# Finer ordering of a hybrid block's instruction streams: split norms and projection, three-deep buffers, split scales

**Trace summary.** One profiled execution on the slowest core, in us unless ns is written; L12 is line 12 of the kernel. 1 busy time (PEld: TensorE's weight loads), 2 busy tenths in 40 slices (PEclk: granted clock), 3 DMA queues, 4 the chain that ended last, 5 costly groups with the idle time before them and its releaser, 6 DMA issues.

```text
span 123.2 us, 1980 instructions; the slowest of 8 cores (121.3 to 123.2 us)
## 1 busy us (share of the span) xinstructions
PE 112.8 (92%) x588; PEld 84.1 (68%) x588; DVE 99.8 (81%) x291; ACT 70.7 (57%) x161; POOL 48.3 (39%) x78
## 2 busy tenths in 40 slices
PE   5997989999988997999999999969999998999991
PEld 2344376578666885769899877737675787898970
DVE  0424899899899999999999898785689999998621
ACT  4063339478769585375555958284769646554410
POOL 3050000799522352534465296363161433355100
PEclk9999999999999999999999999996899999999999
DMA  3899910000000000000000000000000000001111
GB/s 62 256 298 303 317 68 0 0 5 0 3 0 3 0 0 0 0 0 5 0 3 0 0 0 8 0 0 0 0 0 0 0 8 0 3 0 43 43 45 45
DMA packets 2315, 4.67 MB, mean 38 GB/s; under 512 B 256, under 2 KB 768, under 8 KB 2304
## 3 DMA queue, kind: packets, MB, share of 16 engines
q1 hardware_dynamic: 2304, 4.54, 12.0%
HBM read 4.02 MB, written 0.52 MB: 37 GB/s over the span
## 4 chain that ended last, share of the span: by engine, by line
PE 40%; DVE 20%; issue 14%; ACT 8%; DMA 8%; POOL 5%; SPq 2%; POOLq 0%; ACTq 0%; DVEq 0%
PE dn_ps L1439 14%; PE gu_ps L1407 9%; DMA wst<-in_w_gate_up_dram 8%; PE side_ps L1290 3%; PE h_ps L1423 3%; PE side_ps L1331 3%; POOL hq L325 3%; ACT wk L500 2%; DVE wst L802 2%; DVE wmax L781 2%; DVE h L910 2%; PE side_ps L1474 2%; DVE X L838 2%; PE side_ps L1483 1%; ACT L427 1%
## 5 line engine op out<-in xcount | busy, mean ns | idle before, releaser
L325 POOL TENSOR_TENSOR hq<-hk,hs 128x512 f32<-128x512 bf16 (+1 forms) x16 | 13.5, 852 | 16.8 <-DVE hk L764 16.8
L1407 PE MATMUL gu_ps<-wgu_hi,xT_hi 128*128 128x512 f32 (+1 forms) x48 | 16.2, 419 | 1.5 <-DVE xT_lo L892 1.5
L1439 PE MATMUL dn_ps<-wd_hi,hT_hi 128*128 128x256 f32 (+1 forms) x48 | 15.0, 312 | 0.4 <-DVE X L950 0.2
L528 ACT ACTIVATE silu<-gu_ps 128x256 f32<-128x256 f32 (+1 forms) x24 | 8.7, 364 | 10.4 <-PE gu_ps L1407 9.3
L1407 PE MATMUL gu_ps<-wgu_lo,xT_hi 128*128 128x512 f32 (+1 forms) x48 | 14.2, 376 | 0.0
L1407 PE MATMUL gu_ps<-wgu_hi,xT_lo 128*128 128x512 f32 (+1 forms) x48 | 14.1, 376 | 0.0
L299 POOL TENSOR_TENSOR wst<-wk,wscale 128x1024 f32<-128x1024 bf16 (+2 forms) x5 | 8.1, 1628 | 15.0 <-DVE wk L764 15.0
L1439 PE MATMUL dn_ps<-wd_lo,hT_hi 128*128 128x256 f32 (+1 forms) x48 | 13.4, 278 | 0.0
L1439 PE MATMUL dn_ps<-wd_hi,hT_lo 128*128 128x256 f32 (+1 forms) x48 | 13.3, 278 | 0.0
L314 POOL TENSOR_TENSOR xq<-xk,xs 128x256 f32<-128x256 bf16 x8 | 5.6, 697 | 18.6 <-DVE xk L764 18.6
L544 ACT ACTIVATE hT_hi<-h_ps 128x512 fp32r<-128x512 f32 (+1 forms) x16 | 7.6, 489 | 7.2 <-PE h_ps L1423 6.9
(11 more groups left out here) (124 smaller groups left out, 266.5 us busy)
## 6 DMA issues: line engine op xcount, KB each, us to landing
wst<-in_w_gate_up_dram SPq DMA_DIRECT2D x2, 512.0 KB, 9.0
wst<-in_w_down_dram SPq DMA_DIRECT2D x2, 352.0 KB, 10.2
X<-in_x_dram SPq DMA_DIRECT2D x2, 256.0 KB, 4.3
out_dram<-X SPq DMA_DIRECT2D x4, 128.0 KB, 1.9
wst<-in_w_gate_up_dram SPq DMA_DIRECT2D x1, 384.0 KB, 10.1
params<-in_small_dram SPq DMA_DIRECT2D x1, 275.0 KB, 5.6
wspT<-in_w_spin_t_dram SPq DMA_DIRECT2D x1, 256.0 KB, 4.8
wjT<-in_w_j_t_dram SPq DMA_DIRECT2D x1, 256.0 KB, 8.4
```

What stands on the lines that cost most here:

```text
L325: nc.gpsimd.tensor_tensor(blocks(hq[:, s, at]), blocks(hk[:, s, at].bitcast(BF16)), per_block(hs1[:, s, b0:b1], b1 - b0), ALU.mult).then_i ...
L528: nc.scalar.activation(silu[:, n % 2, at], G[j][:, 0:at.stop - at.start], ACT.Silu).then_inc(f_silu_done, 1)
L1407: last = nc.tensor.matmul(gu_ps[:, to], left[:, n % 2, c], right[:, c, to], start=(k == 0 and c == 0), stop=(k == 2 and c == C - 1))
L1439: last = nc.tensor.matmul(DN[:, 0:D], left[0:rows, n % 2, c], right[0:rows, c], start=(c == 0 and k == 0), stop=(c == FC - 1 and k == 2))
```

**Old kernel.**

- time, median of 2 runs: 125.02 us (124.82 to 125.23)
- the profiled execution's own time: 125.03 us
- its span on the slowest core (core 6): 123.2 us
- spans of the other cores: 121.3 to 122.9 us
- granted TensorE clock: 1.000 on cores 0 to 5, 0.986 on cores 6 and 7
- busy: TensorE: 112.8 us (92%)
- busy: VectorE: 99.8 us (81%)
- busy: ScalarE: 70.7 us (57%)
- busy: GpSimd: 48.3 us (39%)
- chain that ended last: PE 40%, DVE 20%, issue 14%, ACT 8%, DMA 8%, POOL 5%

**Task.**

```python
def layernorm(x): return (x - x.mean(-1)) / sqrt(x.var(-1) + 1e-5)

def attn_a(x):                      # x: 512 x 256 per core
    s = x @ W_spin.T + b_spin
    glob = mean(s, tokens) @ W_global.T
    scores = (s @ W_J.T) @ s.T / sqrt(256)
    return tanh(beta * (s + glob + softmax(scores) @ s))

def attn_b(x):                      # a scan over tokens with 16 states
    delta = softplus(x @ W_delta.T + b_delta).mean(-1)
    h[t] = exp(delta[t] * -exp(A_log)) * h[t-1] + delta[t] * (x[t] @ B.T)
    return h @ C.T + D * x

def fp4(x):                         # blocks of 16 along the last dim
    scale = max(max|xb| / 6, 1e-12)
    return nearest_of([0, .5, 1, 1.5, 2, 3, 4, 6], |xb| / scale) * sign(xb) * scale

def ffn(x):                         # gate, up: 704 x 256; down: 256 x 704
    h = silu(fp4(x) @ fp4(W_gate).T) * (fp4(x) @ fp4(W_up).T)
    return fp4(h) @ fp4(W_down).T

x = x + attn_a(layernorm(x));  x = x + ffn(layernorm(x))
x = x + attn_b(layernorm(x));  x = x + ffn(layernorm(x))
```

**Modification.**

- `a_norm`: tiles 0 and 2 are normalised on ScalarE as before, tiles 1 and 3 on VectorE.
- `a_sT`: the first projection is done in halves of 256 tokens, each after its own `a_lnT`.
- `tables`: a table set can be loaded by a step of its own. All four `a_exp` now stand ahead of the first `a_tanh`, and the load for tanh stands between them.
- The feed-forward's buffers are DEPTH = 3 deep instead of 2, with the waits that go with them.
- The last tile's scales and reciprocals are taken in two parts, the first after two of three maxima (`scale_part`, `scale_count`).
- The lists of steps of all four engines are in a new order; from the step `s_lnT(2)` on, TensorE's list stands as before.

The core of the diff (`n % 2` became `n % DEPTH` in every `x_*` and `f_*` step; the rest of the lists is left out):

```diff
@@ -83,6 +83,7 @@
     N_GU = len(GU_PIECES)
     N_W = N_GU + WDT
     WARM_UP = 4
+    DEPTH = 3
...
-        xn, xq = sb("xn", [P, 2, D]), sb("xq", [P, 2, D])
-        xk = sb("xk", [P, 2, D], U16)
...
+        xn, xq = sb("xn", [P, DEPTH, D]), sb("xq", [P, DEPTH, D])
+        xk = sb("xk", [P, DEPTH, D], U16)
...
+
+        LAST = 2 * T - 1
+
+        def scale_part(k):
+
+            n, whole, first = min(k, LAST), slice(0, HB), PARTS[0].stop // BLK
+            if k < LAST:
+                return n, whole, 3 * n + 3
+            return (n, slice(0, first), 3 * n + 2) if k == LAST else (n, slice(first, HB), 3 * n + 3)
+
+        def scale_count(n, part):
+
+            return n + 1 + (part if n == LAST else 0)
...
@@ -433,13 +448,15 @@
                                      scale=norm["rstd"][:, i:i + 1]).then_inc(norm["ln_done"], 1)
 
             def a_norm(t):
-                normalise(normA, t, 2, t, lnA[:, t])
+                act.wait_ge(normA["bias_done"], t // 2 + 1)
+                nc.scalar.activation(lnA[:, t], X[:, t], ACT.Identity, bias=normA["bias"][:, t:t + 1],
+                                     scale=normA["rstd"][:, t:t + 1]).then_inc(normA["ln_done"], 1)
 
             def x_norm(n):
-                if n >= 2:
-
-                    act.wait_ge(x_code_done, n - 1)
-                normalise(normX, n, 1, n % T, xn[:, n % 2])
+                if n >= DEPTH:
+
+                    act.wait_ge(x_code_done, n - DEPTH + 1)
+                normalise(normX, n, 1, n % T, xn[:, n % DEPTH])
...
@@ -450,7 +467,7 @@
 
                 if o == 0:
                     act.wait_ge(small_loaded, 16)
-                act.wait_ge(a_sT_ready, o + 1)
+                act.wait_ge(a_sT_ready, C * (PAIRS - 1) + o + 1)
...
                     act.wait_ge(a_probT_ready, t - 1)
+                tables(EXP_LN)
                 nc.scalar.activation(prob[:, t % 2], S[t % 2], ACT.Exp, bias=nmax[:, t:t + 1],
                                      accum_out=rsum[:, t:t + 1]).then_inc(a_exp_done, 1)
-                if t == T - 1:
-                    tables(TANH_SILU)
...
             def a_tanh(t):
+                tables(TANH_SILU)
                 act.wait_ge(a_mix_done, t + 1)
                 nc.scalar.activation(sg[:, t], sg[:, t], ACT.Tanh, scale=beta_c).then_inc(a_tanh_done, 1)
 
             def s_expA():
+                tables(EXP_LN)
                 act.wait_ge(small_loaded, 16)
                 nc.scalar.activation(expA[:], alog, ACT.Exp).then_inc(expA_done, 1)
...
             def s_exp(t):
+                tables(EXP_LN)
                 act.wait_ge(s_zabs_done, C * t + C)
                 nc.scalar.activation(zabs[:, t % 2], zabs[:, t % 2], ACT.Exp, scale=-1.0).then_inc(s_exp_done, 1)
 
             def s_log(t):
+                tables(EXP_LN)
                 act.wait_ge(s_exp_done, t + 1)
...
+            tables(EXP_LN)
             a_norm(0)
-            a_norm(1)
             a_norm(2)
-            a_norm(3)
             a_lnT(0)
             a_lnT(1)
             a_sT(0)
             a_sT(1)
             w_code(0)
+            a_eT(0)
+            a_gi()
             w_code(1)
-            a_eT(0)
             a_eT(1)
+            w_code(2)
             a_stok(0)
             a_stok(1)
+            a_exp(0)
+            w_copy(0)
+            w_copy(1)
+            a_exp(1)
+            a_probT(0)
+            a_exp(2)
+            w_code(3)
             s_expA()
-            a_exp(0)
-            a_gi()
...
-            w_copy(1)
-            w_code(2)
-            a_exp(1)
-            w_code(3)
-            a_exp(2)
+            a_probT(1)
+            a_exp(3)
             a_tanh(0)
             w_copy(2)
-            a_probT(1)
+            a_probT(2)
+            a_tanh(1)
+            x_norm(0)
...
+            def a_norm(t):
+                dve.wait_ge(normA["rstd_done"], t // 2 + 1)
+                nc.vector.tensor_scalar(lnA[:, t], X[:, t], normA["mv"][:, t, 0:1], normA["rstd"][:, t:t + 1],
+                                        ALU.subtract, ALU.mult).then_inc(a_ln2_done, 1)
...
             def x_s1(n):
 
-                s = n % 2
+                s = n % DEPTH
                 dve.wait_ge(x_max_done, n + 1)
-                if n >= 2:
-                    dve.wait_ge(x_q_done, n - 1)
+                if n >= DEPTH:
+                    dve.wait_ge(x_q_done, n - DEPTH + 1)
                 nc.vector.tensor_scalar(xs1[:, s], xmax[:, s], UP_S * TIE_DOWN / FP4_MAX, UP_S * FP4_TINY, ALU.mult,
...
+            def f_s1(k):
+
+                n, at, thirds_done = scale_part(k)
+                s = n % DEPTH
+                dve.wait_ge(f_max_done, thirds_done)
+                if n >= DEPTH:
+                    dve.wait_ge(f_q_done, 2 * (n - DEPTH) + 2)
+                nc.vector.tensor_scalar(hs1[:, s, at], hmax[:, s, at], UP_Q * UP_S * TIE_DOWN / FP4_MAX, UP_S * FP4_TINY, ALU.mult,
                                         ALU.max).then_inc(f_s1_done, 1)
 
-            def f_inv(n):
-                s = n % 2
-                dve.wait_ge(f_s1_done, n + 1)
-                nc.vector.reciprocal(hinv[:, s], hs1[:, s]).then_inc(f_inv_done, 1)
+            def f_inv(k):
+                n, at, _ = scale_part(k)
+                s = n % DEPTH
+                dve.wait_ge(f_s1_done, k + 1)
+                nc.vector.reciprocal(hinv[:, s, at], hs1[:, s, at]).then_inc(f_inv_done, 1)
 
             def f_y(i):
                 n, part = divmod(i, 2)
-                s, at = n % 2, PARTS[part]
+                s, at = n % DEPTH, PARTS[part]
                 b0, b1 = at.start // BLK, at.stop // BLK
-                dve.wait_ge(f_inv_done, n + 1)
+                dve.wait_ge(f_inv_done, scale_count(n, part))
...
@@ -993,170 +1019,172 @@
             a_aggr(2)
             a_aggr(3)
             a_bias(0)
+            a_norm(1)
             a_bias(1)
+            a_norm(3)
             w_max(0)
+            w_max(1)
             w_s1(0)
+            w_s1(1)
             w_inv(0)
-            w_max(1)
-            w_s1(1)
             w_max(2)
+            w_y(0)
+            w_inv(1)
             w_s1(2)
-            w_inv(1)
+            w_max(3)
             w_inv(2)
-            w_y(0)
             w_y(1)
-            w_max(3)
+            w_y(2)
+            w_s1(3)
+            w_shift(0)
+            w_shift(1)
             w_max(4)
-            w_s1(3)
-            w_y(2)
-            w_shift(0)
+            w_inv(3)
+            a_nmax(0)
+            a_nmax(1)
...
                     pe.wait_ge(ident_done, 1)
-                pe.wait_ge(normA["ln_done"], 2 * p + 2)
+                pe.wait_ge(normA["ln_done"], p + 1)
...
                     last = nc.tensor.matmul(to, weights[:, c, o * P:(o + 1) * P], src[:, c], start=(c == 0), stop=(c == C - 1))
                 return last
...
+            def a_sT(i):
+                p, o = divmod(i, C)
+                pe.wait_ge(a_lnT_done, p + 1)
+                if i == 0:
                     pe.wait_ge(wsp_loaded, 16)
-                project(H[o], wspT, o, lnT).then_inc(a_sT_ready, 1)
+                at = slice(p * PT, (p + 1) * PT)
+                project(H[o][:, at], wspT, o, lnT[:, :, at]).then_inc(a_sT_ready, 1)
...
@@ -1507,71 +1540,73 @@
             a_lnT(1)
             a_sT(0)
             a_sT(1)
+            a_sT(2)
+            a_sT(3)
             a_stok(0)
+            a_stok(1)
+            a_gi()
             a_eT(0)
-            a_stok(1)
             a_eT(1)
             a_score(0)
             a_score(1)
-            a_gi()
             w_T(0)
             w_T(1)
+            a_score(2)
             a_probT(0)
-            a_score(2)
+            a_score(3)
+            a_probT(1)
             a_av(0)
-            a_probT(1)
+            a_probT(2)
             w_T(2)
+            a_av(1)
+            a_probT(3)
             w_T(3)
```

More of the change, by code:

```diff
@@ L648, in _ @@
             f_silu(6)
-            x_T(3)
             f_silu(7)
             f_silu(8)
+            f_code(2)
+            f_hT(0)
+            f_code(3)
+            f_hT(1)
+            f_silu(9)
             w_copy(9)
[L653 to L656, removed]
             f_hT(2)
-            f_silu(9)
             f_code(4)
@@ L684, in _ @@
             s_log(1)
+            s_zrelu(2)
+            s_zrelu(3)
             s_lnT(2)
@@ L944, in f_shift @@
                 dve.wait_ge(f_code_done, i + 1)
-                shift(hk[:, n % 2, PARTS[part]]).then_inc(f_shift_done, 1)
+                shift(hk[:, n % DEPTH, PARTS[part]]).then_inc(f_shift_done, 1)
             def f_add(n):
@@ L1041, in _ @@
[L1041 to L1042 removed]
             a_add(1)
             x_stats(1)
[L1045 to L1055 removed]
+            s_negA()
+            x_aggr(1)
+            x_max(0)
+            w_lo(3)
+            x_s1(0)
+            x_bias(1)
+            x_inv(0)
+            a_mix(2)
@@ L1056, in _ @@
+            x_y(0)
             x_max(1)
             x_s1(1)
+            x_shift(0)
```

(164 more changed lines are left out.)

271 lines of the change are left out of this document (115 added, 156 removed).

**Estimate beforehand.** VectorE was taken to bound most of the kernel and TensorE its tail, so only VectorE's idle time could be won: 1.0 - 0.7 + 1.2 + 0.4 + 0.3 = 2.2 us, giving 122.8 us, between 120.3 and 125.6.

**Effect.** Change in run time: +0.92%.

The changed kernel takes 126.09 us (median of 12 runs) against 125.02 us before (10 runs beside them): ratio 1.0092, 95% interval 1.0066 to 1.0118. It is 0.9% slower. The profiled execution took 125.64 us with a span of 123.9 us on its slowest core, core 3. One run of each kernel (134.81 and 136.05 us), far above all others, counts in the medians and is left out of the ratio.

The account below looks back on a forecast made before the run.

Parts of the forecast that it names:

- VectorE bounds, its work does not shrink, so only its idle time can be won: Most of the kernel: VectorE's idle time of 1.94 us between 13.3 and 42, 0.10 to 66, 4.75 to 90, 0.85 to 108.
- About 1 us of the idle time in the attention comes back: Attention: all exponentials ahead of the first tanh bring tiles 1 to 3 earlier; about 1 of 1.94 us idle is won.
- The first piece's scale and reciprocal, moved behind the second maximum, cost 0.7 us: Weight preparation on VectorE: about 0.75 us of steps, before in the second piece's shadow, now behind its maximum; minus 0.7 us.
- The scan stage gives 1.2 us, the part behind it 0.4: Scan stage and after: the looser order recovers about 1.2 of 4.75 us idle, and 0.4 us later.
- Three-deep buffers remove waits that cost little: Feed-forward buffers: third buffers remove waits that cost little in VectorE's full stretch; no size of its own.
- The tail gives 0.3 us, as TensorE is full there: Kernel's end: four down projections stay; starting the last tile's first part early gives about 0.3 us.
- The norms on two engines and the projection in halves: Start: two norms fall where VectorE waits for weights anyway; no gain was counted for them, and the halves were not mentioned.
- The strongest way to the other side: Tanh table load delays tile 0 by 1.3 us, 0.7 not won back, scan waits a microsecond: 127.9 us; over 2% slower: 0.08.

**Why the prediction was wrong.**

The forecast was 122.8 us, 2.2 us faster; the kernel became 1.07 us slower (126.09 against 125.02 us, ratio 1.0092, 1.0066 to 1.0118), outside the range of 120.3 to 125.6 us.

**The main cause.** The new order of the attention part brings tile 0 through it later, and tile 0's quantised input opens the feed-forward. Counted from the second copy of the transposed norms (the projection's input), tile 0's mix ends after 21.18 us instead of 19.66 (+1.52) and its tanh after 22.36 instead of 20.20 (+2.16); the steps behind the tanh give back 1.24 us, and the low part of its quantised input is ready after 30.82 us instead of 29.90 (+0.92). Where the weights bind, the low part comes 27.86 us after the maximum of the second weight piece instead of 27.36 (+0.50). From there to the last addition both kernels take 77.7 us on cores at full clock. With the low clock of the scan stage taken away from both, by three short dummy products, they take 124.80 and 123.94 us: 0.86 us apart, the size of the first shift.

**Step by step.**

- *VectorE bounds, its work does not shrink, so only its idle time can be won.* The work did not shrink: 100.2 us busy against 99.8, and the idle time went from 1.94 to 2.48 us up to 42 us. But busy time held waiting too: a step of 0.18 us took 1.62 us on core 5 of the changed kernel, until GpSimd's product was done. And the forecast did not draw the doubt that lies in its own first step: a fixed list on a full engine only trades one tile for another.
- *About 1 us of the idle time in the attention comes back.* This is the step that failed, in its sign. The forecast followed tiles 1 to 3, whose residuals do come earlier (the last exp at 31.19 us instead of 35.57), and not tile 0, on which the next stage waits. In the changed kernel tile 0's mix waits for VectorE's own list: VectorE has at most 0.12 us of gaps in the 6 to 7 us ahead of it, and the value product that it takes was over 0.04 to 1.14 us earlier.

  The mix comes 1.52 us later for two reasons there. The third score maximum starts 0.61 us later (17.15 us after the projection's input instead of 16.54), because a small scale step ahead of it ends only with GpSimd's second weight product, and GpSimd now forms the sum with the global influence before that product. And the way from that maximum to the mix grew from 2.65 to 3.56 us, as the last weight piece's reciprocal and scaling and the fourth score maximum now stand ahead of the mix. On ScalarE, the table load of 1.28 us ends right where the first tanh begins (+0.64 us).

  With the global influence moved back on TensorE, ScalarE and GpSimd the small scale step ended at 15.90 us instead of 16.33, the mix came 0.43 us earlier, and the ratio to the kernel before was 1.0018; with one table set for exp and tanh the first tanh ended 0.63 us earlier, and the ratio was 1.0013. The changed kernel's is 1.0092, and neither interval (up to 1.0057 and 1.0043) meets its own (from 1.0066): both placements are shown to cost, though the traces explain only 0.42 and 0.29 us of the 0.9 and 1.0 us that the ratios moved. The three VectorE steps ahead of the mix are read from the timelines; they were put back only together with the whole old order of the attention part, with which the way from the third maximum to the mix took 2.64 us again. TensorE's later score and value products, 19.74 instead of 18.06 us from the first transposes to the first value product, were not what tile 0 waited for last.
- *The first piece's scale and reciprocal, moved behind the second maximum, cost 0.7 us.* A delay exists, its price by itself is open. Where the weights bind, tile 0 is mixed 18.22 instead of 17.11 us after the second maximum, and its low part is 0.50 us later; two of eight cores came to that bound in the changed kernel's trace. That is the whole order and the table load together: with one table set for exp and tanh the earliest low part comes 27.58 us after the maximum, which leaves 0.22 us over the kernel before for all else.
- *The scan stage gives 1.2 us, the part behind it 0.4.* The first was near, the second missed in its sign. From the fifth tile's low part to the end of the scan it is 10.30 us instead of 11.20, a gain of 0.90 us, but the last feed-forward then takes 24.97 instead of 24.17 us and gives back 0.80, and the first one took 0.17 more. The sum is 77.7 us before and after.
- *Three-deep buffers remove waits that cost little.* Nothing in the traces speaks against it: the 77.7 us did not move with them. Depth alone was not run.
- *The tail gives 0.3 us, as TensorE is full there.* It gave none: the last store follows the last addition after 2.2 to 2.5 us in both, and the time up to it is in the 77.7 us.
- *The norms on two engines and the projection in halves* had no term. The halves give 0.47 us (4.48 to 4.01 us from the `lnT` copy to the `sT` copy), which the order then spends. The norms end 0.4 us earlier (8.20 against 8.61 us, median of the cores), and TensorE does not see it: its dummy products hold the first transposes back until 9.1 to 10.7 us, in both kernels. With two dummy products fewer the cores at full clock ended at 121.5 to 122.2 us in the profiled execution; the eight cores of the changed kernel with its clock held end at 121.9 to 122.7 us.
- *The strongest way to the other side* named the table load ahead of the first tanh. The mechanism was right: the first tanh ends 2.16 us later after the projection's input, 0.63 of it by the load, as one table set for exp and tanh showed. The price of 2.9 us in all was too high: 0.29 of the 0.63 us reached the low part of tile 0, which came 0.92 us later in all, and the scan stage took 0.90 us less, not 1 us more.

**What the low clock did, and did not do.** The changed kernel's cores fall to the low clock around 84 us more often: 69 of 96 times (8 cores in 12 executions), the kernel before 41 of 144 times (18 executions, taken later, beside the experiments). That looked like a cause, but the gap stays without it: 0.86 us with three dummy products in both kernels, 1.07 us without. The time is that of the slowest of eight cores, and in all of these 12 and 18 executions the slowest was one that had fallen, so both kernels paid for it. A share of some tenths of a microsecond is not ruled out.

**What to carry to other kernels.**

Before a reordering is priced by idle time, look for the first step that the next stage waits for, and follow that one tile through the new lists of every engine, the full engine's own list first; earlier second and third tiles are worth nothing while the engine that takes them is full. Ask also which engine a short step will run beside: here a step of 0.18 us took up to 1.97 us. A new order is one piece: half of it (here the new second part behind the old first, ratio 1.0144) need not be faster than either whole. On several cores a cost that strikes one core in four is nearly always in the time already, and little was added here when it struck almost three in four.

**What the hardware showed that was not expected.**

TensorE's first products run at the low level, and the end of that differs from core to core. The dummy products from 1 to 4.9 us, a group view of the changed kernel's core 3, and those from 9 to 9.6 us:

```profile
L1526 PE MATMUL gu_ps<-ident 128*128 128x512 f32 x4 | 3.8, 1101 | 1.5 <-POOL ident L356 1.5
L1526 PE MATMUL gu_ps<-ident 128*128 128x512 f32 x2 | 1.0, 592 | 0.0
```

One takes 1101 ns on average in the first view and 592 ns in the second. In the trace the change falls at 4.5 to 7.7 us on different cores, so the first transposes, which stand behind the dummy products (7 calls, 14 instructions), start at 9.1 to 10.7 us, and the steps up to tile 0's quantised input inherit that spread where the weights do not bind. The Trainium skill, "TensorE: Matmul & The Clock Gate", "Part 1: The HAM clock gate", says that the default state is throttled and that activity releases it, and that the ramp varies from run to run. The trace agrees on the low start and shows the variation between cores of one execution; the same page of the Trainium skill has it at 500 ns either way, here the earliest and the latest core are 3.2 us apart.

A TensorE that waited little gave the clock up: on the slowest core of the changed kernel it waited 0.67 and 0.50 us, with smaller gaps between, and was busy for 1.70 of 3.00 us from 81 to 84 us (2.56 with the dummy products). The granted clock from 84 to 88 us was 0.57 then, between its levels of 2.4 and 1.2 GHz because the stretch holds both, and the cores that fell took 1.3 to 1.7 us longer from tile 0's low part to the last addition. Three dummy products of 0.2 us held it at 1.00, and the kernel before gained 1.2% by them, about what the whole change moved. The waits alone do not decide it: core 4 of the same execution was as little busy, 2.10 of 3.40 us up to 84 us like the slowest core, and kept the high clock. The five cores that fell had first reached the high clock at 4.5 to 5.7 us, the three that did not at 6.9 to 7.7 us.

A table load cost 1.28 us and no more: the read of the accumulator before it ends at 31.95 us, the load runs from 31.96 to 33.24, and the tanh starts at 33.26. The Trainium skill, "ScalarE: Activation LUTs", "What ACT_TABLE_LOAD costs", gives about 1283 ns for the load, which agrees, and a drain of about 1380 ns on top, which this trace does not show.

A VectorE step that began during a GpSimd product ended with it. The 0.18 us scale step on 128x44 began 0.00 to 1.09 us after the start of GpSimd's weight product, took 0.89 to 1.97 us, and on all eight cores of the changed kernel ended 0.04 to 0.05 us after that product. With the product for the global influence moved back it fell into GpSimd's sum instead, and ended 0.04 to 0.05 us after that one. The profile counts this time as busy.
